# One decoder layer on one core: offsets and negated maxima made by VectorE operations on two tensors instead of operations with a scalar constant

## The chip, the cores and the metric

The kernel runs on one core of a Trainium2 chip. The metric is the device time in microseconds (us) of one execution, lower is better. Engines are named as in the profile: PE (TensorE matmul), PEld (TensorE weight load), DVE (VectorE), ACT (ScalarE), POOL (GpSimd), SP (SyncE).

## The reference

A pre-normalised transformer layer on x of shape 4 x 1024 x 512: sparse attention, then a mixture of experts.

```
x = x + attn(layernorm(x), ...)      # 16 heads, 409 routed keys per head
x = x + ffn(layernorm(x), ...)       # 64 experts, 6 chosen per token, and a shared expert

layernorm(x) = (x - mean) / sqrt(var + 1e-5)
logits  = xf @ gate_w.T
scores  = softmax(logits)
gate_vals, idx = top_k(scores, 6)
```

The change touches three small computations in it. Two are the offset -mean / sqrt(var + eps) of each of the two layer norms; ScalarE computes rs * x + offset for a row. The third is the negated maximum of a token's 64 gate logits, the bias of the softmax's exp.

## The kernel before

The kernel is a chain of five blocks, each ended by a barrier of all engines. Their tiles are named by a letter: a (`normalise_and_route`), b (`project_and_rank`), c (`attend`), d (`project_out_and_route`) and f (`feed_forward`). The order of the work in each block is written out by hand for every engine, and semaphores join them. An engine does its instructions in that order.

**Block a** walks over 8 halves n of 512 rows, each of four 128-row tiles j. For a half:

- DVE takes statistics (`take_stats`, L221 and L224), ACT takes the root of the variance (`root`, L262), DVE its reciprocal `a_rs` (L228) and the offset `a_offset` (L230); both lie in `invert`.
- Three of the four tiles are normalised by ACT (`normalise`, L268), which waits for the offset. The fourth is normalised by POOL (L200, one tensor with two per-partition scalars: the mean and `a_rs`). POOL waits only for the reciprocal (`inverted`), not for the offset.
- PE transposes the normalised tiles (L320), ACT copies them out as a high part (L299), DVE makes the low part (L237, `take_low`), and PE multiplies both by the router's weights.
- From the third half on, ACT and POOL also split a quarter of the QKV weights (`qkv_high`, L64, and `qkv_low`, L69). POOL's `qkv_low` for n stands right behind its tile of half n, and so ahead of its tile of the next one.

In the loop DVE does `take_low(n)`, `invert(n + 2)`, `take_stats(n + 3)`; ACT copies half n, splits a weight, writes logits, then `normalise(n + 2)` and `root(n + 3)`.

**Block d** walks over 8 halves too, with ten steps. POOL adds the bias to the four tiles of x (L1375) when x has landed. DVE adds the projected attention (L1290), takes statistics, then the reciprocal (L1298) and `d_offset` (L1300) of the half before; ACT normalises its four tiles (L1397), and PE transposes them (L1454). Two steps later DVE ranks the gate logits and makes `d_nmax` (L1318), which ACT's exp (L1406) takes.

Of the kernel before, what the change touches and what calls it, by code (L numbers as in the profile page):

```python
# [11 lines left out]
P = 128  # L12
# [114 lines left out]
def normalise_and_route(nc, t, qkv, ahead, xt, cs, wide, region, over_sixth, over_seventh):  # L127

    BLOCKS, SLOTS, BANKS = Transposed.BLOCKS, 4, 6
    BY_SCALAR = 3  # L130
    with ExitStack() as ctx:
        used = []

        def sem(name):
            used.append(ctx.enter_context(nc.semaphore(name)))
            return used[-1]
# [7 lines left out]
        mv = region("a_mv", [P, SLOTS, 4, 2])  # L144
        sd = region("a_sd", [P, SLOTS, 4])
        rs = region("a_rs", [P, SLOTS, 4])
        offset = region("a_offset", [P, SLOTS, 4])
        eps = region("a_eps", [P, 1])
        warm = region("a_warm", [P, 1])
        br = region("a_br", [HEADS, 1])  # L150
# [3 lines left out]
        ident_in, wr_zeroed, wr_in, br_in, cs_in, wide_in = (sem(f"a_{n}") for n in ("ident_in", "wr_zeroed", "wr_in", "br_in", "cs_in", "wide_in"))  # L154
        first_in = [sem(f"a_first_in{j}") for j in range(4)]
        x_in = [sem(f"a_x_in{s}") for s in range(SLOTS)]
        eps_set, stat_step, aggregated, rooted, inverted, normed = (
            sem(f"a_{n}") for n in ("eps_set", "stat_step", "aggregated", "rooted", "inverted", "normed"))
        offset_set, last_normed = sem("a_offset_set"), sem("a_last_normed")
        wr_high, wr_low = sem("a_wr_high"), sem("a_wr_low")  # L160
        turned_done, xh_done, xl_done = sem("a_turned_done"), sem("a_xh_done"), sem("a_xl_done")
        logits_done, logits_out = sem("a_logits_done"), sem("a_logits_out")
# [5 lines left out]
        def loaded(n):  # L168
            return 16 * (n // SLOTS + (0 if n % SLOTS == 0 else 1))

        @block.sync
        def _(sp):
            for j in range(4):
                sp.dma_start(x[0][:, j], x_dram[0][:, j]).then_inc(first_in[j], 16)
            for n in range(1, SLOTS):
                sp.dma_start(x[n][:], x_dram[n]).then_inc(x_in[n], 16)
            qkv.load(sp, [t["wq"], t["wk"], t["wv"]])
            for n in range(BLOCKS):
                if n + SLOTS < BLOCKS:

                    sp.wait_ge(turned_done, KD * (n + 1))
                    sp.dma_start(x[n % SLOTS][:], x_dram[n + SLOTS]).then_inc(x_in[n % SLOTS], 16)
                if n == SLOTS - 1:
                    sp.dma_start(cs[:], t["cs"].rearrange("j p a c -> p j a c")).then_inc(cs_in, 16)
                    at = 0
                    for bias in (t["bq"], t["bk"], t["bv"]):
                        sp.dma_start(wide[:, at:at + bias.shape[0]], bias.rearrange("(o n) -> o n", o=1).broadcast_to([P, bias.shape[0]])).then_inc(wide_in, 16)
                        at += bias.shape[0]
                sp.wait_ge(logits_out, n + 1)
                sp.dma_start(t["lg"][n // 2, :, n % 2 * HALF:(n % 2 + 1) * HALF], lg[:]).then_inc(ahead.lg_stored, 16)  # L190
            sp.wait_ge(wide_in, 48)
            sp.wait_ge(cs_in, 16)
# [15 lines left out]
        @block.vector  # L208
        def _(dve):
            def take_stats(n):  # L210
                s = n % SLOTS
                if n >= SLOTS:

                    dve.wait_ge(normed, BY_SCALAR * (n - SLOTS + 1))
                    dve.wait_ge(last_normed, n - SLOTS + 1)
                for j in range(4):
                    if n == 0:
                        dve.wait_ge(first_in[j], 16)
                    elif j == 0:
                        dve.wait_ge(x_in[s], loaded(n))  # L220
                    nc.vector.bn_stats(stats[:, s, j], x[s][:, j]).then_inc(stat_step, 1)  # L221
                for j in range(4):
                    dve.wait_ge(stat_step, 4 * n + j + 1)
                    nc.vector.bn_aggr(mv[:, s, j], stats[:, s, j]).then_inc(aggregated, 1)  # L224

            def invert(n):
                dve.wait_ge(rooted, n + 1)
                nc.vector.reciprocal(rs[:, n % SLOTS], sd[:, n % SLOTS]).then_inc(inverted, 1)  # L228
                dve.wait_ge(inverted, n + 1)
                nc.vector.scalar_tensor_tensor(out=offset[:, n % SLOTS], in0=mv[:, n % SLOTS, :, 0], scalar=-1.0, in1=rs[:, n % SLOTS],  # L230
                                               op0=ALU.mult, op1=ALU.mult).then_inc(offset_set, 1)

            def take_low(n):
                for k in range(KD):
                    at = KD * n + k
                    dve.wait_ge(xh_done, at + 1)
                    nc.vector.tensor_tensor(xt.low[n][:, k], turned[at % BANKS][:], xt.high[n][:, k].bitcast(F32), ALU.subtract).then_inc(xl_done, 1)  # L237

            nc.vector.memset(eps[:], EPS).then_inc(eps_set, 1)
            take_stats(0)  # L240
            invert(0)
            take_stats(1)
            invert(1)
            dve.wait_ge(wr_high, 1)
            nc.vector.tensor_tensor(wrl[:], wr[:], wrh[:].bitcast(F32), ALU.subtract).then_inc(wr_low, 1)
            for n in range(BLOCKS):
                take_low(n)
                if n == 0:
                    take_stats(2)
                if n + 2 < BLOCKS:  # L250
                    invert(n + 2)
                if n + 3 < BLOCKS:
                    take_stats(n + 3)
# [891 lines left out]
def project_out_and_route(nc, t, wo, ahead, half0, region):  # L1145
# [4 lines left out]
    with ExitStack() as ctx:  # L1150
        sb = region
        sem = lambda name: ctx.enter_context(nc.semaphore(name))
# [5 lines left out]
        zero = sb("d_zero", [P, ROW])  # L1158
# [10 lines left out]
        mv = sb("d_mv", [P, 4, 2])  # L1169
        sd = sb("d_sd", [P, 4])  # L1170
        rs = sb("d_rs", [P, 4])
        offset = sb("d_offset", [P, 4])
        xt = sb("d_xt", [P, 2, KD, HALF])
        lt = sb("d_lt", [P, HALF])
        lg = sb("d_lg", [P, 4, EXPERTS])
        best = sb("d_best", [P, 4, 8])
        at = sb("d_at", [P, 4, 8], U32)
        nmax = sb("d_nmax", [P, 4])
# [10 lines left out]
        consts, zeroed = sem("d_consts"), sem("d_zeroed")  # L1189
        att_in = [half0.att_in, sem("d_att_in")]  # L1190
        x_in = [half0.x_in, sem("d_x_in")]
        wide_in, biased, offset_set = sem("d_wide_in"), sem("d_biased"), sem("d_offset_set")
        later_high, later_low, projected, added, stat, aggregated = (sem(f"d_{n}") for n in ("later_high", "later_low", "projected", "added", "stat", "aggregated"))
        rooted, inverted, normed, turned, xt_done = (sem(f"d_{n}") for n in ("rooted", "inverted", "normed", "turned", "xt_done"))
        gated, gate_out, lt_turned, ranked, nmax_done = (sem(f"d_{n}") for n in ("gated", "gate_out", "lt_turned", "ranked", "nmax_done"))
# [82 lines left out]
        def _(dve):  # L1278
# [15 lines left out]
            def normalise(n):  # L1294
                dve.wait_ge(rooted, n + 1)
                if n:
                    dve.wait_ge(normed, 4 * n)
                nc.vector.reciprocal(rs[:], sd[:]).then_inc(inverted, 1)  # L1298
                dve.wait_ge(inverted, n + 1)
                nc.vector.scalar_tensor_tensor(out=offset[:], in0=mv[:, :, 0], scalar=-1.0, in1=rs[:], op0=ALU.mult, op1=ALU.mult).then_inc(offset_set, 1)  # L1300

            def rank(b, u, n, first):

                dve.wait_ge(lt_turned, n + 1)
                if first:
                    dve.wait_ge(consts, 48)
                if not first:

                    dve.wait_ge(row_done, 4 * n)
                    dve.wait_ge(order_turned, n)  # L1310
                nc.vector.tensor_copy(lg[:], pl[:].rearrange("p (j e) -> p j e", j=4)[:, :, 0:EXPERTS]).then_inc(ranked, 1)
                dve.wait_ge(ranked, 1)
                for j in range(4):
                    nc.vector.max(best[:, j], lg[:, j]).then_inc(ranked, 1)
                for j in range(4):
                    dve.wait_ge(ranked, j + 2)
                    nc.vector.max_index(at[:, j], best[:, j], lg[:, j]).then_inc(ranked, 1)
                nc.vector.tensor_scalar(nmax[:], best[:, :, 0], -1.0, None, ALU.mult).then_inc(nmax_done, 1)  # L1318
                for j in range(4):
                    dve.wait_ge(ranked, 9 + j)  # L1320

                    nc.vector.tensor_tensor(hit[:], names[:], at[:, j, 0:CHOSEN].rearrange("p (o k) -> p o k", o=1).broadcast_to([P, EXPERTS, CHOSEN]),
                                            ALU.is_equal).then_inc(ranked, 1)
                    dve.wait_ge(ranked, 10 + j)
                    nc.vector.tensor_reduce(mask[:, j], hit[:], AX_X, ALU.add).then_inc(masked, 1)
                    dve.wait_ge(masked, 4 * n + j + 1)
                    nc.vector.tensor_scalar(order[:, j], mask[:, j], left[:, n, j:j + 1], None, ALU.mult).then_inc(order_done, 1)
# [762 lines left out]
```

## Time and profile before

| | us |
|---|---|
| median of 3 runs | 1920.04 |
| lowest and highest | 1914.69, 1923.27 |
| the profiled execution | 1924.22 |
| its span, first to last instruction | 1922.4 |

Each row of a timeline stands for one or several instructions of one line: where it starts, how long it lasts, the engine, the line, what it writes and reads, and in brackets the idle time ahead of it with what ended that. An instruction's stamp is its start; the stamp of the one behind it can lie a little ahead of its end, since an engine takes the next one up while the last is still writing.

### The profile page before, as it was taken

To read this page: it belongs to the slowest core of one execution; us is meant where nothing else is said; L and a number is where in the kernel's file an instruction comes from. 1 tells how busy PE (TensorE), PEld (TensorE's weight loads), DVE (VectorE), ACT (ScalarE), POOL (GpSimd) and SP (SyncE) were. 2 spreads that over 40 slices of the span, in tenths; PEclk is the share of its full clock that TensorE was granted. 3 is DMA by queue.
4 is the path that set the end of the run, shared out by engine and by line. 5 is a ranking of instruction groups with operands and counts; after the bars stand their busy time and mean duration, and the time that the engine had idled before them with its cause. 6 is when DMAs were issued, how large, how long until landed. Compare 5 with 4: busy or idle time off the path is not lost. (4 is left out here: it accounts for less than half of the span.)

```text
span 1922.4 us, 28024 instructions
## 1 busy us (share of the span) xinstructions
PE 1794.2 (93%) x10057; PEld 1384.3 (72%) x10057; DVE 1333.6 (69%) x2349; ACT 1027.1 (53%) x1909; POOL 867.3 (45%) x790
## 2 busy tenths in 40 slices
PE   5899988999999999998994899999999999999997
PEld 4688865555555555546662899999899999989996
DVE  7699856566566556644985886777777777767774
ACT  5555544555555555553664323665566656555653
POOL 3378777666666666433230123333333434334332
PEclk9899997999999999999997899999999999999998
DMA  6155674343343343226875623889798978988884
GB/s 219 32 177 172 204 220 101 91 96 74 89 102 81 81 99 89 60 68 207 298 259 211 178 44 104 260 240 277 241 271 259 282 241 264 271 253 249 267 255 81
DMA packets 169866, 339.68 MB, mean 177 GB/s; under 512 B 22432, under 2 KB 75424, under 8 KB 160096
## 3 DMA queue, kind: packets, MB, share of 16 engines
q1 hardware_dynamic: 143424, 280.09, 46.0%
q0 software_dynamic: 25600, 57.70, 13.9%
q8 instruction: 81, 1.33, 0.3%
q14 instruction: 57, 0.47, 0.1%
q10 hardware_dynamic: 704, 0.10, 0.0%
HBM read 240.32 MB, written 95.19 MB: 175 GB/s over the span
## 5 line engine op out<-in xcount | busy, mean ns | idle before, releaser
L884 DVE TENSOR_REDUCE c_mx<-c_unit 128x2 f32<-128x832 f32 x256 | 253.0, 1020 | 211.4 <-PE c_unit L1046 210.9
L968 ACT ACTIVATE c_e<-c_ps 128x512 f32<-128x512 f32 x416 | 244.7, 602 | 244.4 <-PE c_ps L1060 217.3
L1672 DVE TENSOR_TENSOR f_w_low<-f_raw,f_w_high 128x704 fp32r<-128x704 f32 x256 | 220.7, 909 | 58.1 <-ACT f_w_high L1801 58.1
L853 POOL TENSOR_TENSOR c_es<-c_e 128x512 f32<-128x512 f32 x128 | 166.9, 1328 | 167.9 <-ACT c_e L968 167.9
L1639 POOL DMA_INDIRECT out<-f_y,f_row_at x64 | 120.3, 1880 | 255.1 <-DMA out<-f_y,f_row_at 124.4
L115 POOL DMA_INDIRECT ahead_rows<-kv_scratch,ahead_rowidx x208 | 198.2, 953 | 58.6 <-issue 55.5
L1801 ACT CAST f_w_high<-f_raw 128x704 fp32r<-128x704 f32 x256 | 185.3, 782 | 55.9 <-PE f_up L1877 55.6
L1821 ACT ACTIVATE f_silu<-f_up 128x352 f32<-128x352 f32 x128 | 59.2, 463 | 204.7 <-PE f_up L1877 204.7
L1877 PE MATMUL f_up<-f_sup_high,f_xs_high 128*128 128x352 f32 x512 | 130.4, 337 | 21.4 <-DVE f_sup_low L1662 16.2
L1677 DVE TENSOR_TENSOR f_w_low<-f_raw,f_w_high 128x512 fp32r<-128x512 f32 (+1 forms) x192 | 132.1, 708 | 22.2 <-ACT f_w_high L1809 22.2
L1639 POOL DMA_INDIRECT out<-f_z,f_token_at x32 | 51.3, 1605 | 189.6 <-DMA out<-f_y,f_row_at 131.3
L1877 PE MATMUL f_up<-f_sup_low,f_xs_high 128*128 128x352 f32 x512 | 126.2, 328 | 0.0
L1877 PE MATMUL f_up<-f_sup_high,f_xs_low 128*128 128x352 f32 x512 | 126.0, 328 | 0.0
L1809 ACT CAST f_w_high<-f_raw 128x512 fp32r<-128x512 f32 (+1 forms) x192 | 114.2, 626 | 21.6 <-PE f_py L1914 20.4
L1877 PE MATMUL f_up<-f_w_high,f_xr_high 128*128 128x352 f32 x512 | 125.6, 326 | 0.0
L1877 PE MATMUL f_up<-f_w_high,f_xr_low 128*128 128x352 f32 x512 | 123.8, 323 | 0.0
L1877 PE MATMUL f_up<-f_w_low,f_xr_high 128*128 128x352 f32 x512 | 123.8, 323 | 0.0
L1728 DVE TENSOR_TENSOR f_h<-f_silu,f_up 128x352 f32<-128x352 f32 x128 | 66.3, 518 | 69.5 <-ACT f_silu L1821 68.2
L1624 POOL TENSOR_TENSOR f_xs_low<-f_xraw,f_xs_high 128x512 fp32r<-128x512 f32 x32 | 46.5, 1454 | 138.0 <-ACT f_xs_high L1793 117.7
L1877 PEld LDWEIGHTS f_up<-f_sup_high,f_xs_high 128*128 128x128 f32 x512 | 89.9, 193 | 24.2 <-issue 22.6
L426 POOL TENSOR_TENSOR b_rot<-b_qkc,b_qks 128x256 f32<-128x256 f32 (+1 forms) x120 | 71.4, 617 | 57.9 <-DVE b_qks L520 55.6
L1079 PE MATMUL c_pout<-c_e,c_v 128*32 128x512 f32 x768 | 97.0, 608 | 0.0
(247 smaller groups left out, 4595.9 us busy)
## 6 DMA issues: line engine op xcount, KB each, us to landing
f_raw<-w SPq DMA_DIRECT2D x64, 1408.0 KB, 6.8
f_raw<-w SPq DMA_DIRECT2D x64, 512.0 KB, 7.4
kv_scratch<-b_kvrow SPq DMA_DIRECT2D x32, 512.0 KB, 3.1
f_raw<-w SPq DMA_DIRECT2D x64, 192.0 KB, 8.8
qh_scratch<-b_qh SPq DMA_DIRECT2D x32, 256.0 KB, 2.7
ql_scratch<-b_ql SPq DMA_DIRECT2D x32, 256.0 KB, 2.3
ahead_q<-qh_scratch SPq DMA_DIRECT2D x32, 256.0 KB, 4.2
c_q<-qh_scratch SPq DMA_DIRECT2D x32, 256.0 KB, 4.4
```

What stands on the lines that cost most here:

```text
L115: nc.gpsimd.indirect_dma_start(self.rows[:, g % 2, n], None, t["kv"][0:(g * 4 // HEADS + 1) * S * KV_HEADS], bass.IndirectOffsetOnAxis(sel ...
L426: engine.tensor_tensor(heads(rot[:, u, cols])[:, :, a:a + DH // 2], heads(qkc[:, u, cols])[:, :, a:a + DH // 2], heads(qks[:, u, cols])[:, ...
L853: nc.gpsimd.tensor_tensor(es[:, u, j], e[:, u, j], e[:, u, 4 + j], ALU.add).then_inc(added, 1)
L884: nc.vector.tensor_reduce(mx[:, h, 2 * m:2 * m + 2, j], unit_of("scores", g, h, p)[:, :, 0:SLOTS], AX_X, ALU.max).then_inc(s1_read, 1)
L968: nc.scalar.activation(e[:, tt % 2, n], ps[at % 2][:], ACT.Exp, scale=SCALE).then_inc(exp_done, 1)
L1079: nc.tensor.matmul(pout[head_rows(j), :], v[:, s, j * FULL + c], e[:, tt % 2, 4 * c + j], start=(c == 0), stop=False)
L1639: nc.gpsimd.indirect_dma_start(t["out"], bass.IndirectOffsetOnAxis(rows[:, what[1]:what[1] + 1], 0), source, None, compute_op=ALU.add).the ...
L1672: nc.vector.tensor_tensor(w13[1][:, at], raw13[:, r % 2, k], w13[0][:, at].bitcast(F32), ALU.subtract).then_inc(w13_low, 1)
L1677: nc.vector.tensor_tensor(w2[1][rows, at], raw2[rows, r % 2, c], w2[0][rows, at].bitcast(F32), ALU.subtract).then_inc(w2_low, 1)
L1801: nc.scalar.copy(w13[0][:, chunk % RING13], raw13[:, r % 2, k]).then_inc(w13_high, 1)
L1809: nc.scalar.copy(w2[0][rows, chunk % RING2], raw2[rows, r % 2, c]).then_inc(w2_high, 1)
L1877: done = nc.tensor.matmul(up[i % 2][:, part, 0:INTER], x, w[:, cols], start=first, stop=last)
```

## The change

Where one operation with the constant -1 made the offset, `-1 * mean * rs`, two stand now: `shift = mean * rs`, a wait on a new semaphore, and `offset = zero - shift`, with a tile of zeros as the first tensor. In block a the zeros are a new tile, set once ahead of the first statistics; in block d they are the first four columns of a tile of zeros that was there. `d_nmax` becomes `zero - best` instead of `best * -1`. No other instruction is changed, and none changes its place.

```diff
 # block a
+        shift = region("a_shift", [P, SLOTS, 4])
+        zero = region("a_zero", [P, 4])
...
                 nc.vector.reciprocal(rs[:, n % SLOTS], sd[:, n % SLOTS]).then_inc(inverted, 1)
                 dve.wait_ge(inverted, n + 1)
-                nc.vector.scalar_tensor_tensor(out=offset[:, n % SLOTS], in0=mv[:, n % SLOTS, :, 0], scalar=-1.0, in1=rs[:, n % SLOTS],
-                                               op0=ALU.mult, op1=ALU.mult).then_inc(offset_set, 1)
+                nc.vector.tensor_tensor(shift[:, n % SLOTS], mv[:, n % SLOTS, :, 0], rs[:, n % SLOTS], ALU.mult).then_inc(shifted, 1)
+                dve.wait_ge(shifted, n + 1)
+                nc.vector.tensor_tensor(offset[:, n % SLOTS], zero[:], shift[:, n % SLOTS], ALU.subtract).then_inc(offset_set, 1)
...
             nc.vector.memset(eps[:], EPS).then_inc(eps_set, 1)
+            nc.vector.memset(zero[:], 0.0).then_inc(eps_set, 1)
+            dve.wait_ge(eps_set, 2)
             take_stats(0)
 # block d
+        shift = sb("d_shift", [P, 4])
...
                 nc.vector.reciprocal(rs[:], sd[:]).then_inc(inverted, 1)
                 dve.wait_ge(inverted, n + 1)
-                nc.vector.scalar_tensor_tensor(out=offset[:], in0=mv[:, :, 0], scalar=-1.0, in1=rs[:], op0=ALU.mult, op1=ALU.mult).then_inc(offset_set, 1)
+                nc.vector.tensor_tensor(shift[:], mv[:, :, 0], rs[:], ALU.mult).then_inc(shifted, 1)
+                dve.wait_ge(shifted, n + 1)
+                nc.vector.tensor_tensor(offset[:], zero[:, 0:4], shift[:], ALU.subtract).then_inc(offset_set, 1)
...
-                nc.vector.tensor_scalar(nmax[:], best[:, :, 0], -1.0, None, ALU.mult).then_inc(nmax_done, 1)
+                nc.vector.tensor_tensor(nmax[:], zero[:, 0:4], best[:, :, 0], ALU.subtract).then_inc(nmax_done, 1)
```

## Rows read from the trace of the kernel before

**Rows 1.** Two tiles' instructions: count, least, median and greatest duration in ns.

```profile
L230 DVE SCALAR_TENSOR_TENSOR a_offset<-a_mv,a_rs x8: 161/1206/2276, 8.7 to 59.8; 128x4 f32<-128x4 f32 x8
...
L1318 DVE TENSOR_SCALAR d_nmax<-d_best x8: 149/623/657, 915.0 to 1037.2; 128x4 f32<-128x4 f32 x8
```

**Rows 2.** Timeline, block a, a full turn of the loop.

```profile
51.25 0.17 DVE L228 RECIPROCAL a_rs<-a_sd 128x4 f32<-128x4 f32 x1
51.30 2.40 POOL L69 TENSOR_TENSOR qkv_low<-a_qkv_raw,qkv_high 128x1024 fp32r<-128x1024 f32 x1 [3.92 <-ACT qkv_high L64]
51.45 2.27 DVE L230 SCALAR_TENSOR_TENSOR a_offset<-a_mv,a_rs 128x4 f32<-128x4 f32 x1
...
53.65 2.46 DVE L221 BATCH_NORM_STATS2 a_stats<-a_x 128x6 f32<-128x512 f32 x4
53.69 2.07 POOL L200 TENSOR_SCALAR a_x<-a_x,a_mv,a_rs 128x512 f32<-128x512 f32 x1
53.75 2.23 ACT L268 ACTIVATE a_x<-a_x,a_offset,a_rs 128x512 f32<-128x512 f32 x3 [1.98 <-DVE a_offset L230]
56.03 0.35 DVE L224 BATCH_NORM_AGGREGATE a_mv<-a_stats 128x2 f32<-128x6 f32 x4
...
57.22 2.48 DVE L237 TENSOR_TENSOR xt_low<-a_turned,xt_high 128x512 fp32r<-128x512 f32 x4 [0.84 <-ACT xt_high L299]
...
59.62 0.17 DVE L228 RECIPROCAL a_rs<-a_sd 128x4 f32<-128x4 f32 x1
```

**Rows 3.** Timeline, block a, the first statistics and the first half's offset.

```profile
3.71 1.47 DVE L221 BATCH_NORM_STATS2 a_stats<-a_x 128x6 f32<-128x512 f32 x2 [2.83 <-DMA a_x<-x]
...
8.48 0.18 DVE L228 RECIPROCAL a_rs<-a_sd 128x4 f32<-128x4 f32 x1 [0.36 <-ACT a_sd L262]
8.69 0.16 DVE L230 SCALAR_TENSOR_TENSOR a_offset<-a_mv,a_rs 128x4 f32<-128x4 f32 x1
8.76 2.08 POOL L200 TENSOR_SCALAR a_x<-a_x,a_mv,a_rs 128x512 f32<-128x512 f32 x1 [7.49 <-DVE a_rs L228]
...
10.12 0.70 DVE L221 BATCH_NORM_STATS2 a_stats<-a_x 128x6 f32<-128x512 f32 x1 [1.27 <-DMA a_x<-x]
```

**Rows 4.** Timeline, block a, right behind the second half's offset.

```profile
13.58 2.58 POOL L200 TENSOR_SCALAR a_x<-a_x,a_mv,a_rs 128x512 f32<-128x512 f32 x1 [2.73 <-DVE a_rs L228]
13.59 0.70 DVE L245 TENSOR_TENSOR a_wrl<-a_wr,a_wrh 128x512 fp32r<-128x512 f32 x1
```

**Rows 5.** Timeline, block b: DVE and POOL, both with two SBUF tensors.

```profile
240.15 0.58 DVE L544 TENSOR_TENSOR b_early_key<-b_early_key,b_late_key 64x409 f32<-64x409 f32 x1
240.53 0.79 POOL L445 TENSOR_TENSOR b_qkc<-b_kvrow,cs 128x256 f32<-128x256 f32 x1 [1.42 <-ACT b_kvrow L591]
240.76 1.00 DVE L546 TENSOR_TENSOR b_early_key<-b_early_key,b_won 64x409 f32<-64x409 f32 x1
```

**Rows 6.** Groups of DVE: busy us, mean ns of one, idle time before.

```profile
L1662 DVE TENSOR_TENSOR f_sup_low<-f_raw,f_sup_high 128x704 fp32r<-128x704 f32 x8 | 6.6, 886 | 9.8 <-ACT f_sup_high L1781 9.8
...
L1300 DVE SCALAR_TENSOR_TENSOR d_offset<-d_mv,d_rs 128x4 f32<-128x4 f32 x8 | 3.5, 432 | 0.3
...
L1667 DVE TENSOR_TENSOR f_sdown_low<-f_raw,f_sdown_high 128x512 fp32r<-128x512 f32 x4 | 2.6, 687 | 1.4 <-ACT f_sdown_high L1787 1.4
```

**Rows 7.** Timelines, block d: offsets with POOL at work or about to be.

```profile
910.63 2.54 POOL L1375 TENSOR_TENSOR first_x<-first_x,d_wide 128x512 f32<-128x512 f32 x2 [17.39 <-DMA first_x<-x]
910.65 1.30 DVE L1300 SCALAR_TENSOR_TENSOR d_offset<-d_mv,d_rs 128x4 f32<-128x4 f32 x1
...
967.44 0.16 DVE L1300 SCALAR_TENSOR_TENSOR d_offset<-d_mv,d_rs 128x4 f32<-128x4 f32 x1
967.51 1.29 POOL L1375 TENSOR_TENSOR d_x<-d_x,d_wide 128x512 f32<-128x512 f32 x1 [13.60 <-DMA d_x<-x]
```

**Rows 8.** Waits in block d: how long in all, how often, the longest.

```profile
PE d_pt L1454 <- ACT d_xrow L1397: 8.2, 6, 5.1
...
ACT d_xrow L1397 <- DVE d_offset L1300: 6.2, 8, 1.6
```

More of the change, by code:

```diff
@@ L158, in normalise_and_route @@
             sem(f"a_{n}") for n in ("eps_set", "stat_step", "aggregated", "rooted", "inverted", "normed"))
-        offset_set, last_normed = sem("a_offset_set"), sem("a_last_normed")
+        shifted, offset_set, last_normed = sem("a_shifted"), sem("a_offset_set"), sem("a_last_normed")
         wr_high, wr_low = sem("a_wr_high"), sem("a_wr_low")
@@ L1191, in project_out_and_route @@
         x_in = [half0.x_in, sem("d_x_in")]
-        wide_in, biased, offset_set = sem("d_wide_in"), sem("d_biased"), sem("d_offset_set")
+        wide_in, biased, shifted, offset_set = sem("d_wide_in"), sem("d_biased"), sem("d_shifted"), sem("d_offset_set")
         later_high, later_low, projected, added, stat, aggregated = (sem(f"d_{n}") for n in ("later_high", "later_low", "projected", "added", "stat", "aggregated"))
```

## The prediction

> **What bounds the kernel now.** The change touches microseconds in a kernel of 1900, so the shares of busy time say little. I read what each changed instruction takes, then the timeline around it, to see what it waits for and who waits for it. The tiles' own view comes first: the offset of block a works on 4 columns and takes 161 ns at least, but 2276 at most and 1206 in the median [rows 1]. Something holds half of the eight back. The timeline shows what [rows 2]: at 51.45 DVE takes up the offset while POOL runs `qkv_low` (51.30, for 2.40 us), and the offset ends at 53.72, 0.02 us behind POOL's end at 53.70. The same picture stands at four halves. In the other four POOL's own tile starts 0.07 us behind the offset's stamp, and the offset takes 0.16 [rows 3].
>
> Block a is one serial ring. From one reciprocal (51.25) to the next (59.62) are 8.37 us: offset (ends 53.72), statistics (until 56.38), ACT's root and high copy, four low parts (57.22 to 59.70), reciprocal [rows 2]. ACT's normalisation waits for the offset too and ends (55.98) before its root. DVE works in order, so whatever delays the offset delays the statistics behind it, and the whole ring by as much. A barrier ends the block, so the delay reaches the end of the kernel.
>
> In block d, PE is the busy engine, but it waits for ACT's normalised tiles six times, 8.2 us in all [rows 8], 5.1 of them in the last step. ACT waits for the offset in each of the eight steps. So a later offset is a later PE there as well.
>
> **The change, part by part.** *The memset of zeros and its wait* stand where DVE waits 2.83 us for the first x [rows 3]. That wait hides it; without it the cost would be one operation of 4 columns, 0.2 us.
>
> *The first operation (`shift`)* has the inputs, place and waits of the old one. I give it the old duration: 0.16 us free, or until POOL is done. Its bounds: it can't take less than 0.15, the 149 ns of the shortest 4-column operation [rows 1]; a two-tensor operation without a constant might not be held by POOL, which is a rival below.
>
> *The second operation (`offset`)* is the new cost. Where nothing holds it, it costs a start-to-start step of two dependent small operations: 8.48 to 8.69, 0.21 us [rows 3]. What holds it is decided by POOL, because POOL's tile waits only for the reciprocal and starts between the two DVE operations. Halves 0 to 3: the second operation would be stamped at 8.69 + 0.21 = 8.90, and POOL's tile is stamped 8.76 and lasts until 10.84 [rows 3].
>
> Does a POOL tile with per-partition scalars hold a DVE operation with two SBUF tensors? No row shows DVE behind L200. The reverse is shown: behind the second offset stands a DVE operation with two SBUF tensors, `a_wrl` (its wait was long over). It runs undisturbed in 0.70, and L200 takes 2.58 instead of 2.08 [rows 4]. So the two exclude each other. The size tells who asks when. DVE streams a column in (886 - 687) / (704 - 512) = 1.04 ns [rows 6], so 512 columns occupy 0.53 us. `a_wrl` is stamped 0.01 behind L200 and cost it 0.50. Hence L200 began to ask as if it were a DVE operation stamped 0.01 + 0.53 - 0.50 = 0.04 behind its own stamp. The new operation comes 0.14 behind it: POOL is first. I take it to hold until its end, as `qkv_low` does. Then offset ends at 10.84 + 0.02 = 10.86 instead of 8.85, 2.01 us later. The bounds of this cost are 0.21 (DVE slips in) and 2.01 per half.
>
> The Trainium skill ("SBUF — State Buffer", "Who interferes with whom") has it that a DVE instruction with two SBUF inputs and a GpSimd instruction that reads SBUF exclude each other, and that the one that comes second waits for the whole of the first. Rows 4 and the 2.27 us of rows 2 agree; by that rule the cost is 2.0 us, and without it 0.2.
>
> Halves 4 to 7: `shift` ends at 53.72 as the old offset did, POOL's next tile is stamped 53.69, and the second DVE operation would be stamped 0.03 behind the end of the one it waits for (8.66 to 8.69), at 53.75 [rows 2, 3]. That is 0.06 behind POOL's stamp, against the 0.04 found above: POOL is first again, but by 0.02 us, which is the weak place of this sum. If so the offset ends at 53.69 + 2.07 + 0.02 = 55.78, 2.06 us later.
>
> Sum of block a: the first half counts only in part, since DVE waited for x until 10.12 in any case [rows 3], and now goes on at 10.87: 0.75. Halves 1 to 3: 2.01 x 3 = 6.0. Halves 4 to 7: 2.06 x 4 = 8.2. Together 15.0 us. Nothing gives it back: SP's loads of x were there long before (statistics at 53.65 follow the offset at once), and ACT, PE and POOL's `qkv_low` keep their distances in the ring.
>
> *Block d.* The same two operations, with POOL's bias additions as the other party: four in a row, 1.25 us apart (2.54 for two, the second overlapping) [rows 7]. Three of the eight offsets found POOL at work, as the one at 910.65 that took 1.30; together the eight took 3.5 us where 8 x 0.16 are 1.3, so 2.2 us were spent behind POOL [rows 6, 7]. In these three the next addition is stamped about 0.06 ahead of its end, so the second operation, 0.03 behind that end, is second again and waits for one more addition: 1.23 us each. At 967.44 the offset went first and POOL started at 967.51; the second operation (967.65) waits until 968.80: 1.2 us. The other four offsets have no addition at work or beginning within 0.21 us: 0.21 each. Sum 3 x 1.23 + 1.2 + 4 x 0.21 = 5.7 us, and PE, which waits for these tiles, passes it on. Bounds: 8 x 0.21 = 1.7 if POOL never comes first, and 8 x 1.25 = 10 if x always lands at the wrong moment.
>
> *The negated maximum* keeps its place: 149 ns free, and 623 in the median when an addition runs [rows 1]. A two-tensor operation takes 161, and waits in the same way; 8 x 0.01 us. DVE's next operation has two SBUF tensors and would wait for POOL in any case. Nothing.
>
> **The sum.** 15.0 + 5.7 = 20.7 us. Against the profiled execution's own 1924.2 that is 1944.9. It lay 4.2 us above the median of the runs, so the forecast is 1941 us, 1.1% slower. This kernel's measurement tells about 0.5% (9.6 us) from no change.
>
> **Rivals.**
> - *POOL is first only where it has 0.1 us to spare* (halves 0 to 3 and block d), and DVE slips in behind `qkv_low`. Speaks for it: the margin of 0.02 us. Against: the sign. Block a: 0.75 + 6.0 + 4 x 0.2 = 7.6; with block d 13.3: 1933 us.
> - *DVE slips in everywhere*, since a POOL tile with per-partition scalars may read late or hold briefly. For: L200 takes 2.08 where an addition of the same size takes 1.25, so part of it may be no reading. Against: the 0.50 of `a_wrl` fixes the asking at 0.04. Price 8 x 0.21 x 2 = 3.4 us: 1923, no measurable change. It decides from the point where L200 asks more than 0.14 us behind its stamp.
> - *The constant was what POOL held back*, so operations on two tensors run free. Saved: 4 x 2.11 in block a and the 2.2 of block d, 10.6; added 3.4: 7.2 us faster, 1913, still within 0.5%. Against: in block b a two-tensor DVE operation takes 1.00 beside POOL and the same shape 0.58 without [rows 5], and `a_wrl` met POOL too. It decides if such operations weren't held.
> - *Dearer than counted*: additions of block d meet more offsets, up to 4 us more: 1945 to 1950.
>
> **How the numbers follow.** Full cost 0.54, half cost 0.24, no cost 0.13, gain 0.04, dearer 0.05. The range takes in full and half cost and the near part of the dearer: 1928 to 1946. Slower by over 0.5%: 0.54 + 0.05 + most of the half case (13.3 us is near the bound), 0.78. Same: 0.13 + 0.03 + 0.04 = 0.20. Faster: 0.02, a gain with luck.
>
> **What would show it.** Right: the second operation of block a lasts about 2.1 us eight times, ending 0.02 behind L200; the ring grows from 8.37 to 10.4 us at the late halves; block b starts 15 us later; `shift` is 0.16 four times and 2.27 four times. In block d four of the second operations take over 1 us. Wrong: a second operation of 0.16 beside a running L200, which ends later instead; or `shift` at 0.16 beside `qkv_low`.

## The result

The changed kernel takes 1925.6 us in the median of 12 runs (1917.2 to 1944.1), the kernel before 1914.3 in as many (1907.8 to 1923.3). The ratio is 1.0062, with a 95% interval of 1.004 to 1.0084: slower, by 0.6%. In a second series it was 1.0037 (1.0015 to 1.0058), 1925.3 us against 1917.6. The forecast was 1941 us and the range 1928 to 1946: the direction was right, the size nearly twice what was measured (20.7 us against 11.3). Part of the gap to 1941 is its starting point, since the 1920.04 of three runs became 1914.26 with more.

The tile views of the changed kernel answer to [rows 1] (least, median and greatest duration in ns). Line numbers are those of the changed kernel.

```profile
L232 DVE TENSOR_TENSOR a_shift<-a_mv,a_rs x8: 161/1210/2271, 8.6 to 61.7; 128x4 f32<-128x4 f32 x8
...
L234 DVE TENSOR_TENSOR a_offset<-a_zero,a_shift x8: 161/181/199, 8.8 to 64.0; 128x4 f32<-128x4 f32 x8
...
L1306 DVE TENSOR_TENSOR d_shift<-d_mv,d_rs x8: 161/164/1221, 903.0 to 1038.9; 128x4 f32<-128x4 f32 x8
...
L1308 DVE TENSOR_TENSOR d_offset<-d_zero,d_shift x8: 161/164/1211, 903.2 to 1039.1; 128x4 f32<-128x4 f32 x8
...
L1326 DVE TENSOR_TENSOR d_nmax<-d_zero,d_best x8: 145/149/641, 926.1 to 1053.7; 128x4 f32<-128x4 f32 x8
```

In block a the first operation repeats what the old one did, 161 to 2271 ns. The second one never takes more than 199 ns. In block d it takes up to 1211. The negated maximum is as it was, 145 free and 641 behind an addition.

The timeline of the first half answers to [rows 3].

```profile
8.41 0.18 DVE L230 RECIPROCAL a_rs<-a_sd 128x4 f32<-128x4 f32 x1 [0.36 <-ACT a_sd L267]
8.62 0.16 DVE L232 TENSOR_TENSOR a_shift<-a_mv,a_rs 128x4 f32<-128x4 f32 x1
8.69 2.09 POOL L202 TENSOR_SCALAR a_x<-a_x,a_mv,a_rs 128x512 f32<-128x512 f32 x1 [7.42 <-DVE a_rs L230]
8.82 0.16 DVE L234 TENSOR_TENSOR a_offset<-a_zero,a_shift 128x4 f32<-128x4 f32 x1
```

POOL's tile was under way for 0.13 us when DVE took up the second operation, and DVE ran through it in 0.16. The forecast had it wait until 10.86. Right behind the second half's offset stands `a_wrl`, the two-tensor operation of [rows 4]:

```profile
14.22 2.08 POOL L202 TENSOR_SCALAR a_x<-a_x,a_mv,a_rs 128x512 f32<-128x512 f32 x1 [3.43 <-DVE a_rs L230]
...
14.43 1.11 DVE L250 TENSOR_TENSOR a_wrl<-a_wr,a_wrh 128x512 fp32r<-128x512 f32 x1
```

In the kernel before, stamped 0.01 us behind POOL's tile, it took 0.70 and the tile 2.58. Here it is stamped 0.21 behind, takes 1.11, and the tile takes 2.08. In `after_again` it is 1.10 and 2.08. So POOL's tile does hold a DVE operation with two SBUF tensors that comes 0.21 us behind it, but for 0.4 us and not to its end. The ring of a late half answers to [rows 2]:

```profile
52.95 0.17 DVE L230 RECIPROCAL a_rs<-a_sd 128x4 f32<-128x4 f32 x1
53.01 2.38 POOL L69 TENSOR_TENSOR qkv_low<-a_qkv_raw,qkv_high 128x1024 fp32r<-128x1024 f32 x1 [4.15 <-ACT qkv_high L64]
53.15 2.26 DVE L232 TENSOR_TENSOR a_shift<-a_mv,a_rs 128x4 f32<-128x4 f32 x1
55.37 2.08 POOL L202 TENSOR_SCALAR a_x<-a_x,a_mv,a_rs 128x512 f32<-128x512 f32 x1
55.44 0.20 DVE L234 TENSOR_TENSOR a_offset<-a_zero,a_shift 128x4 f32<-128x4 f32 x1
...
61.54 0.17 DVE L230 RECIPROCAL a_rs<-a_sd 128x4 f32<-128x4 f32 x1
```

From reciprocal to reciprocal are 8.59 us, 0.22 more than before, where the forecast had 2.06 more. In block d the timeline shows what the forecast described, answering to [rows 7]:

```profile
920.61 3.78 POOL L1383 TENSOR_TENSOR first_x<-first_x,d_wide 128x512 f32<-128x512 f32 x3 [17.43 <-DMA first_x<-x]
920.69 1.22 DVE L1306 TENSOR_TENSOR d_shift<-d_mv,d_rs 128x4 f32<-128x4 f32 x1
921.95 1.21 DVE L1308 TENSOR_TENSOR d_offset<-d_zero,d_shift 128x4 f32<-128x4 f32 x1
923.08 0.68 DVE L1296 TENSOR_TENSOR first_x<-d_po,first_x 128x512 f32<-128x512 f32 x1
923.19 0.82 ACT L1405 ACTIVATE d_xrow<-d_x,d_offset,d_rs 128x512 f32<-128x512 f32 x1 [2.80 <-DVE d_offset L1308]
```

The first operation waits for one addition, the second for the next, and ACT for both. The waits of block d (us in all, how often, longest) went up at the two places of [rows 8], 8.2 to 11.8 and 6.2 to 8.8:

```profile
PE d_pt L1462 <- ACT d_xrow L1405: 11.8, 5, 5.3
...
ACT d_xrow L1405 <- DVE d_offset L1308: 8.8, 8, 2.8
```

The profiled spans, 1922.4 and 1942.3, differ by 19.9 us, which looks like the 20.7 of the forecast and isn't. The table gives the length of each block in the profiled execution of each kernel, from its first instruction to the first of the next block (for f, to the end of the span). The kernels are those of the next section. The profiled execution of `before_again` counts as a slow run (1935.7 us, at a granted clock of 0.971 like the others) and is left out of its ratio.

| us | a | b | c | d | f |
|---|---|---|---|---|---|
| before | 75.1 | 209.1 | 590.5 | 172.2 | 874.9 |
| before_again | 75.4 | 209.2 | 604.4 | 172.7 | 871.4 |
| after | 77.4 | 209.2 | 598.1 | 178.6 | 878.3 |
| after_again | 76.8 | 206.4 | 603.3 | 179.0 | 871.3 |
| a_only | 76.1 | 206.4 | 604.0 | 174.0 | 874.9 |
| d_offsets_only | 74.0 | 209.2 | 584.9 | 178.1 | 874.6 |
| quiet_before | 74.2 | 209.3 | 586.2 | 171.5 | 869.4 |
| quiet_after | 75.8 | 206.4 | 584.7 | 177.4 | 871.2 |
| probe_behind_offset | 89.3 | 206.4 | 593.3 | 175.8 | 868.5 |
| three_steps | 80.3 | 209.2 | 601.7 | 181.2 | 867.4 |
| pool_two_tensors | 80.5 | 209.3 | 606.2 | 180.9 | 873.7 |
| low_behind_tile | 66.0 | 207.9 | 590.3 | 172.0 | 874.3 |
| low_behind_mv_psum | 65.8 | 209.3 | 606.9 | 170.4 | 867.6 |
| quiet_best | 65.9 | 208.0 | 584.7 | 171.9 | 877.1 |

### The profile page after: what moved, and what is told of

It reads as the page before. It is cut to its first block and busy times, and to the rows that moved or that the text cites. A ratio compares the mean times of both kernels' runs of the same rounds, so it can differ in the third digit from the quotient of the medians.

```text
span 1942.3 us, 28042 instructions
## 1 busy us (share of the span) xinstructions
PE 1799.6 (93%) x10057; PEld 1389.9 (72%) x10057; DVE 1349.4 (69%) x2366; ACT 1027.6 (53%) x1909; POOL 865.8 (45%) x790
## 5 line engine op out<-in xcount | busy, mean ns | idle before, releaser
L889 DVE TENSOR_REDUCE c_mx<-c_unit 128x2 f32<-128x832 f32 x256 | 253.5, 1020 | 212.6 <-PE c_unit L1051 211.6
L1640 POOL DMA_INDIRECT f_scratch<-xrow_scratch,f_row_at x64 | 84.3, 1318 | 29.5 <-issue 16.7
```

The costliest lines, as they stand in the source:

```text
L889: nc.vector.tensor_reduce(mx[:, h, 2 * m:2 * m + 2, j], unit_of("scores", g, h, p)[:, :, 0:SLOTS], AX_X, ALU.max).then_inc(s1_read, 1)
L1640: nc.gpsimd.indirect_dma_start(xe[:, r % 3], None, t["xrow"], bass.IndirectOffsetOnAxis(row_at[:, r:r + 1], 0)).then_inc(gathered[r % 3], 16)
```

## The experiments

**Is the difference of 20 us between the profiles the change's?** `before_again` and `after_again` are the two kernels once more, with no edit.

> The kernel before, unchanged, timed and profiled once more. Theory S (scatter): the profiled executions of before and after differ by 19.9 us, of which blocks c and f, whose code is the same in both, hold 7.6 and 3.4 us; this second profile of the same code then shows blocks c and f some us away from 590.5 and 874.9 as well, while block a repeats 75.1 within 0.5. Theory T (the change reaches further than its blocks): blocks c and f repeat within 1 us. Ratio 1.000 within 0.003 by both.

> The changed kernel once more. Theory S: block a 77.4 within 0.5, block d between 176 and 181, block c anywhere from 588 to 600; ratio 1.004 to 1.006, that is 7 to 12 us. Theory T: block c again 598, block f again 878, ratio 1.010. The second operation beside POOL's tile with two per-partition scalars takes 0.16 again, beside an addition of block d up to 1.25.

Ratios 0.9978 (0.9957 to 1.000) and 1.0037 (1.0015 to 1.0058). Block c, whose code is the same in both, took 604.4 us in the kernel before this time, 14 more than in the first profile. `a_only` and `d_offsets_only`, with the same code there, have 604.0 and 584.9. So the theory of scatter holds: 11 of the 19.9 us between the first two profiles lie in blocks c and f, whose lengths move as much between profiles of the same code (f by 3.5 in the kernel before, by 7.0 in the changed one). Blocks a and d repeat within 1 us. The second operation was as short again in block a, and 1.21 us twice in block d.

Block b takes 206.4 us in four of the seven kernels with the new form in block a and 209.1 to 209.3 in all four with the old form and the old order. Where it takes 206.4, its mean granted clock is 0.99 instead of 0.97. No run tells whether the change or chance does this.

**Which block pays?** `a_only` is block a of the changed kernel with block d of the one before. `d_offsets_only` has the new offsets of block d alone:

```diff
 # d_offsets_only: block a and nmax as before, block d:
-                nc.vector.scalar_tensor_tensor(out=offset[:], in0=mv[:, :, 0], scalar=-1.0, in1=rs[:], ...)
+                nc.vector.tensor_tensor(shift[:], mv[:, :, 0], rs[:], ALU.mult).then_inc(shifted, 1)
+                dve.wait_ge(shifted, n + 1)
+                nc.vector.tensor_tensor(offset[:], zero[:, 0:4], shift[:], ALU.subtract).then_inc(offset_set, 1)
```

> The change in block a alone (offset by two operations on two tensors, tile of zeros); block d is that of before. If the second operation costs only its own step, block a is 75.1 + 2.2 = 77.3 us and the ratio 1.001 (0.2 us times 8 and some for the set-up). If the whole loss lay here, 1.006.

> The change of the offsets in block d alone; block a and the negated maximum are those of before. If each second operation that meets an addition waits for one more (1.2 us, in 2 to 4 of 8 steps) and the others cost 0.2, block d is 172.2 + 4 to 6 us and the ratio 1.002 to 1.003. If most of the loss lies here, 1.005. If nothing, PE's wait was hidden: 1.000.

Ratios 1.0017 (0.9994 to 1.0039) and 1.0021 (1.0001 to 1.0041). Each is at the edge of what the runs can tell, so the blocks' lengths decide. With the old form block a took 75.1, 75.4, 74.0 and 74.2 us (before, before_again, d_offsets_only, quiet_before; mean 74.7), with the new one 77.4, 76.8, 76.1 and 75.8 (mean 76.5): 1.8 us. Block d took 172.2, 172.7, 174.0 and 171.5 (mean 172.6) with the old form, and 178.6, 179.0, 178.1 and 177.4 (mean 178.3) with the new one: 5.7 us. Block d pays three quarters of it. The forecast had the shares the other way round.

Three later kernels have the new form in block d too, with 175.8, 181.2 and 180.9 us, and `low_behind_tile` the old one, with 172.0; with them block d's difference is 6.2. The two blocks' 7.5 us is close to the 7.7 between the medians of the second series and leaves some 4 of the first one's 11.3 without a place.

**How long does POOL's tile hold DVE?** The probe puts ten more operations behind each offset of block a, one every 0.2 us. It ran once, in 1935.9 us; only its trace is used.

```diff
+                for _ in range(10):
+                    if n in (0, 1, 4, 5):
+                        nc.vector.tensor_tensor(probe[:], zero[:], shift[:, n % SLOTS], ALU.subtract).then_inc(probed, 1)
+                    else:
+                        nc.vector.scalar_tensor_tensor(out=probe[:], in0=mv[:, n % SLOTS, :, 0], scalar=-1.0, in1=rs[:, n % SLOTS], ...)
+                    # and a wait for it
```

> The changed kernel with ten further operations of DVE behind each offset of block a, each waiting for the one ahead, so that one of them is taken up every 0.2 us while POOL's tile with two per-partition scalars runs: in halves 0, 1, 4 and 5 two-tensor operations, in 2, 3, 6 and 7 the old form with two tensors and the constant. Their results are used by nothing. Theory L (POOL asks late, after reading its scalars): the first one or two take 0.16, one after them waits until POOL's end, 1.4 to 1.8 us. Theory N (this kind of POOL tile never holds a DVE operation on two SBUF tensors for its length): all eighty take 0.16 to 0.2, and POOL's tile grows by little. The form with a constant behaves as the other by both; if the constant mattered, halves 2, 3, 6 and 7 would differ.

The tile view of the probes, and the timeline of one half:

```profile
L239 DVE TENSOR_TENSOR a_probe<-a_zero,a_shift x40: 161/163/589, 9.7 to 57.8; 128x4 f32<-128x4 f32 x40
L241 DVE SCALAR_TENSOR_TENSOR a_probe<-a_mv,a_rs x40: 161/162/588, 24.7 to 79.7; 128x4 f32<-128x4 f32 x40
```

```profile
9.49 2.09 POOL L204 TENSOR_SCALAR a_x<-a_x,a_mv,a_rs 128x512 f32<-128x512 f32 x1 [8.22 <-DVE a_rs L232]
9.61 0.17 DVE L236 TENSOR_TENSOR a_offset<-a_zero,a_shift 128x4 f32<-128x4 f32 x1
9.69 2.35 DVE L239 TENSOR_TENSOR a_probe<-a_zero,a_shift 128x4 f32<-128x4 f32 x10
```

Neither theory stands as written. In every half exactly one probe is long, the first, with 575 to 589 ns; the other nine take 161 to 166. POOL's tile goes on for another 1.3 us behind the first, and seven of the nine start in that time. In the row shown the first lasts from 9.69 to 10.27, so it ends 0.78 behind POOL's stamp (the other nine make up the rest of the 2.35).

POOL's tile holds DVE, but only in a stretch. It begins behind 0.12 (the offset at 9.61 goes free) and not later than 0.20 behind its stamp (the probe at 9.69 doesn't); over all eight halves the latest free one is at 0.13 and the earliest held one at 0.19. The held probe ends at 0.78. It takes 0.16 when free, and `a_wrl`, which takes 0.70 when free, ended 1.32 behind the stamp in the changed kernel; 0.78 - 0.16 and 1.32 - 0.70 both give an estimate of 0.62 for the point where POOL lets go. The tile's length stays at 2.07 to 2.09. The two forms, with and without a constant, are held alike: the constant is not what POOL holds back.

`three_steps` moves the offset itself into that stretch, with one more dependent operation ahead of it:

```diff
+                nc.vector.tensor_tensor(again[:, n % SLOTS], zero[:], shift[:, n % SLOTS], ALU.add).then_inc(againd, 1)
+                dve.wait_ge(againd, n + 1)
-                nc.vector.tensor_tensor(offset[:, n % SLOTS], zero[:], shift[:, n % SLOTS], ALU.subtract).then_inc(offset_set, 1)
+                nc.vector.tensor_tensor(offset[:, n % SLOTS], zero[:], again[:, n % SLOTS], ALU.subtract).then_inc(offset_set, 1)
```

> The changed kernel with one more dependent two-tensor operation between the first and the second in block a (the first result plus zeros), so that the one that makes the offset comes 0.33 us behind POOL's stamp instead of 0.13. Theory: POOL's tile reads from about 0.2 to 0.75 behind its stamp and holds DVE for that alone; the last operation then takes 0.45 to 0.5 and not 2. Each half costs 0.2 + 0.3 more, block a 4 us more than in the changed kernel, the ratio about 1.007. Rival (the tile never holds): 0.16, 1.6 us more.

```profile
8.86 2.09 POOL L204 TENSOR_SCALAR a_x<-a_x,a_mv,a_rs 128x512 f32<-128x512 f32 x1 [7.59 <-DVE a_rs L232]
8.98 0.16 DVE L236 TENSOR_TENSOR a_again<-a_zero,a_shift 128x4 f32<-128x4 f32 x1
9.18 0.46 DVE L238 TENSOR_TENSOR a_offset<-a_zero,a_again 128x4 f32<-128x4 f32 x1
```

The timeline shows the offset held from 9.18 to 9.64, again 0.78 behind POOL's stamp. Block a took 80.3 us, 3.8 more than the mean of the new form, against 4 expected; the ratio is 1.0056 (1.0033 to 1.0078).

**Does the form of POOL's operation decide?** In `pool_two_tensors` POOL squares the row, an operation with two tensor inputs (the same row twice), so a fourth of the rows carry other numbers from there on. It ran once, in 1953.0 us; only its trace is used.

```diff
-  nc.gpsimd.tensor_scalar(rows, rows, mv[:, n % SLOTS, j, 0:1], rs[:, n % SLOTS, j:j + 1], ALU.subtract, ALU.mult)
+  nc.gpsimd.tensor_tensor(rows, rows, rows, ALU.mult)
```

> The changed kernel, with POOL's tile in block a made by an operation on two tensors (it squares the row instead of normalising it, so a fourth of the rows carry other numbers from there on) instead of one tensor with two per-partition scalars. Theory: the form of POOL's operation decides. It takes 1.25 us as the additions of block d do, and the second DVE operation, 0.13 behind its stamp, waits until its end: about 1.15 in each half, block a about 7 us longer than the changed kernel's 77. Rival (what decides is only how late DVE comes): 0.16 again, block a shorter.

```profile
9.12 1.03 POOL L202 TENSOR_TENSOR a_x<-a_x 128x512 f32<-128x512 f32 x1 [7.84 <-DVE a_rs L230]
9.26 0.91 DVE L234 TENSOR_TENSOR a_offset<-a_zero,a_shift 128x4 f32<-128x4 f32 x1
```

```profile
L234 DVE TENSOR_TENSOR a_offset<-a_zero,a_shift x8: 905/934/965, 9.3 to 67.9; 128x4 f32<-128x4 f32 x8
```

The second operation, 0.15 behind POOL's stamp, now waits to POOL's end (10.15) and takes 0.91. In the late halves it comes 0.09 behind the stamp, where beside the tile with scalars it goes free (0.13 still does), and takes 0.96. So the form decides: two tensors hold DVE to the end and nearly from the stamp, one tensor with scalars for a stretch of its time. The ring grew by 0.71 to 0.78 us at each of its last six turns. Block a took 80.5 us and not 84: POOL's operation lasted 1.03 us instead of the 1.25 I had assumed, which is some 1.8 us in eight halves; the rest was not taken apart.

**Taking the wait away where it was.** If POOL's subtraction holds the offset and its tile doesn't, their order costs the kernel before 2.1 us in four halves.

```diff
-                if 3 <= n < 3 + KD:
-                    qkv.take_low(pool, nc.gpsimd, n - 3)
+                if 4 <= n < 4 + KD:
+                    qkv.take_low(pool, nc.gpsimd, n - 4)
```

> The kernel before, with POOL's qkv_low one place later in block a: behind POOL's tile of the next half instead of ahead of it. The offset in halves 4 to 7 then meets POOL's tile with per-partition scalars and not the subtraction of two tensors. If POOL's subtraction holds DVE and the tile doesn't: offset 0.16 in all eight, the ring 8.37 less 2.1 at four halves, block a 75.1 - 8.4 = 67 us, ratio 0.996. If the tile holds it as well: no gain.

```profile
47.76 0.16 DVE L230 SCALAR_TENSOR_TENSOR a_offset<-a_mv,a_rs 128x4 f32<-128x4 f32 x1
47.84 2.07 POOL L200 TENSOR_SCALAR a_x<-a_x,a_mv,a_rs 128x512 f32<-128x512 f32 x1 [1.89 <-DVE a_rs L228]
48.06 2.48 DVE L221 BATCH_NORM_STATS2 a_stats<-a_x 128x6 f32<-128x512 f32 x4
49.88 2.35 POOL L69 TENSOR_TENSOR qkv_low<-a_qkv_raw,qkv_high 128x1024 fp32r<-128x1024 f32 x1
```

All offsets take 0.16, the subtraction lies beside the statistics and the low parts, and block a takes 66.0 us, 8.7 less than the mean of the old form. The ratio is 0.9966 (0.9945 to 0.9986).

For block d, `low_behind_mv_psum` adds to this that the means and variances lie in a PSUM bank:

```diff
-        mv = sb("d_mv", [P, 4, 2])
+        mv = ctx.enter_context(nc.psum_tensor("d_mv", [P, 4, 2], F32))
```

> The kernel before with qkv_low behind POOL's tile in block a, and with block d's means and variances in a free PSUM bank, so that its offset operation has one SBUF tensor. Theory: a DVE operation with one SBUF tensor and one in PSUM isn't held, all eight take 0.16 (before: 3.5 us in all, now 1.3), block d loses 0.5 to 2 us; with block a's 9 us the ratio is 0.994 to 0.996. Rival (the constant is what makes it wait): offsets of about 1 us stay.

```profile
L1300 DVE SCALAR_TENSOR_TENSOR d_offset<-d_mv,d_rs x8: 161/161/161, 899.2 to 1028.6; 128x4 f32<-128x4 f32 x8
```

With one SBUF tensor no offset waits, though four of the eight are stamped while an addition runs, and with the same constant. The negated maximum, which reads one SBUF tensor and writes another with a constant between, is still held in this kernel, 622 to 644 ns five times. So one tensor less isn't by itself what frees an operation. Block d took 170.4 us, 2.2 less than the mean of the old form; in `quiet_best` below, with the same edit, it took 171.9 against 172.0 in `low_behind_tile`, so a gain of the block is not shown. The ratio is 0.9958 (0.9932 to 0.9985), which is that of `low_behind_tile` within its interval.

**Where the scatter comes from.** In block c, DVE copies inverse sums from SBUF to SBUF, spread over 512 columns, 32 times. Its tile view in the kernel before (590.5 us in block c), in `before_again` (604.4) and in `d_offsets_only` (584.9) tells little, since its median hardly moves. PE's wait for it over the whole span does, 5.7, 12.7 and 2.2 us:

```profile
L904 DVE COPY c_wide<-c_inv x32: 427/992/2258, 334.2 to 872.1; 128x512 f32<-128x512 f32 x32
...
PE c_psm L1113 <- DVE c_wide L904: 5.7, 6, 1.2
```

```profile
L904 DVE COPY c_wide<-c_inv x32: 427/996/2681, 336.2 to 886.5; 128x512 f32<-128x512 f32 x32
...
PE c_psm L1113 <- DVE c_wide L904: 12.7, 11, 1.5
```

```profile
PE c_psm L1113 <- DVE c_wide L904: 2.2, 3, 1.2
```

The same copy takes 0.43 us free. Beside POOL's additions of the exponentials (two tensors) it takes about 1.0 when it waits for one of them, and 2.25 or more when it waits for a second in a row. Of the 32, 4, 10 and 1 took 2.2 us or more in these three profiles. The waits cover 7.0 of the 13.9 us between the first two, and 3.5 of the 5.6 to the third. Two kernels, the one before and the changed one, got another form, a maximum over one element:

```diff
-                nc.vector.tensor_copy(wide[:].rearrange("p (c o) -> p c o", o=DH),
-                                      inv[:].rearrange("p (c o) -> p c o", o=1).broadcast_to([P, 4 * MQ, DH])).then_inc(widened, 1)
+                nc.vector.tensor_reduce(wide[:].rearrange("p (c o) -> p c o", o=DH),
+                                        inv[:].rearrange("p (c o q) -> p c o q", o=1, q=1).broadcast_to([P, 4 * MQ, DH, 1]), AX_X, ALU.max).then_inc(widened, 1)
```

> The kernel before, with the copy that spreads the inverse sums in block c (c_wide from c_inv, SBUF to SBUF, 32 times) made by a maximum over one element instead. Theory: the copy takes 0.43 us free and 1.0 or 2.25 behind a POOL addition, and the number of 2.25s (1 to 11 of 32) is what makes block c scatter between 585 and 604 us. A reduction isn't held: all 32 take about 0.7, c_wide sums to 22 us instead of 26 to 39, block c comes to 575 to 585, the time scatters less, ratio about 0.993. Rival: block c scatters from something else, and the ratio is 1.00.

> The changed kernel with the same edit in block c. With that scatter gone the change is to be read from this median against that of the one before it: by the trace 1.9 us in block a and 5.5 in block d, together 7 to 8 us. Rival (the loss of 11 to 12 us between the medians is real): 11 us or more.

```profile
L904 DVE TENSOR_REDUCE c_wide<-c_inv x32: 686/687/689, 335.0 to 866.9; 128x512 f32<-128x512 f32 x32
```

All 32 take 0.69 now, and block c is 586.2, 584.7 and (below) 584.7 us in the three kernels that have it.

The clock is the rival, since block c's mean granted clock moved too, from 0.963 to 0.978. Five profiles have 0.974: with 0, 4, 4, 10 and 13 long copies (`quiet_before`, `before`, `low_behind_tile`, `after`, `three_steps`) block c took 586.2, 590.5, 590.3, 598.1 and 601.7, which is 1.0 to 1.2 us for each long copy. The five profiles of 603 to 607 us have 10 to 14 long copies and a clock of 0.963 to 0.970; that part beyond 1.2 us a copy goes with the lower clock, and what lowered it is open.

The gain in the median, 0.9988 (0.9974 to 1.0002), is not clear of nothing on that chip. `quiet_after` has 1.0049 (1.0032 to 1.0066), 1922.9 us against the 1912.6 of `quiet_before`: 10.3 us, between the two expectations. The blocks a and d account for 1.6 + 5.9 = 7.5 of it; the profiles don't show the other 3, since their spans differ by only 4.9 (block b was 2.9 shorter in `quiet_after`).

**All three together.**

> All three edits: qkv_low behind POOL's tile, block d's means in PSUM, block c's copy as a maximum over one element. By the medians so far 0.9966 and 0.9988 together: 0.995 or lower, 1905 us or less, and less scatter; block a 66, block c 585, block d 171. Rival: the gain in block a is taken back by a later load or by block b, ratio 0.998.

1904.4 us against 1927.3 of the kernel before in the same series, 0.9882 (0.9857 to 0.9907), and its runs lie between 1899 and 1910 where those of the kernel before lay between 1916 and 1940. It is the fastest of all. That it gains more than the parts together (0.9958 and 0.9988 in two series) goes with a slower kernel before in this series, 1927 against 1915. This series ran on another chip than the two before it. The three kernels profiled there with the old copy had 12 to 14 long ones (block c 601.7 to 606.9), the two profiled on the chip of `quiet_before` had 4. So the new copy may be worth more there; that was not measured by itself.

## Why the prediction was wrong

- **What bounds the ring of block a, and that a delay of the offset reaches the end of the block: right.** The ring grew by the step of the second operation, 0.22 us in the half shown, and block a by 1.8 us.
- **The first operation as the old one: right**, 161 to 2271 ns against 161 to 2276.
- **"I take it to hold until its end, as `qkv_low` does": this step failed**, with 15.0 us in the sum where 1.8 were measured. The other form of POOL operation was taken as a model: `qkv_low` subtracts two tensors and holds to its end. The tile reads one tensor with two scalars; its hold begins between 0.13 and 0.19 behind its stamp, and a held small operation is done at 0.78, of 2.08 us. Even a second operation that met it would have taken 0.46 (three_steps) and not 2.0.
- **The asking at 0.04 behind the stamp: wrong too.** It was worked out from the 0.50 us that `a_wrl` took from POOL. An operation stamped 0.13 behind went free, and so did those stamped 0.07 behind it in the late halves, at 0.20 instead of 0.16. The working took `a_wrl` to stand in POOL's way for the 0.53 us of its columns alone. With POOL asking at 0.13 to 0.19, the 0.50 it cost POOL would mean that it did so for 0.62 to 0.68 of its 0.70 us. That is an estimate, and no run tested it.
- **The Trainium skill's rule** ("SBUF — State Buffer", "Who interferes with whom", and for the full wait "Summary: rules for kernel authors") gave 2.0 us per half. Its first part, that a DVE instruction with two SBUF inputs and a reading GpSimd instruction exclude each other, is borne out by the probes of 575 to 589 ns. Its second part, that the second one waits until the first is done, is what the two-tensor forms show (0.91 beside 1.03) and the tile with scalars does not. There the measurement decides.
- **Block d: 5.7 us forecast, 5.7 to 6.2 measured, and the agreement is in part luck.** The wait for one more addition is there, 1.21 us, in two of the eight halves of `after` and `after_again`, in four of `d_offsets_only` and in five of `quiet_after`; the forecast had four. But the block is no longer with five such waits (177.4 us) than with two (178.6 and 179.0), so their number doesn't set its length. Two of them and six steps of 0.2 make 3.7 and not 5.7. In `after` most of the rest lies in the step from 998 to 1020 us, 22.0 long against 18.8, where DVE waited 2.3 us for an addition that waited for x, against 1.5 in the kernel before. It fits that a later offset makes a later store, and SP reloads x only behind that store. No run took this apart, and the same step took 20.7 us in two kernels with the old form (`a_only` and `quiet_before`), so where the rest lies stays open.
- **The negated maximum and the zeros at nothing: right**, 145 to 641 ns against 149 to 657.
- **The rivals.** "DVE slips in everywhere" had 0.13 and described block a; it named its condition, a POOL tile that asks more than 0.14 behind its stamp, and the hold begins at 0.13 to 0.19. In block d, beside two-tensor additions, it did not hold. The rival with half the cost fails in the first four halves, where the second operation took 161 to 165 ns. "The constant was what POOL held back" is refuted by the probes.

## What to carry to other kernels

Before a small DVE operation is put on a chain beside POOL, look at what POOL's operation reads and where in it the DVE operation falls: to a DVE operation with two SBUF tensors, a two-tensor POOL operation costs its own rest, and the one with one tensor and scalars cost between nothing and 0.4 us, by when it was met. A split into two dependent operations doubles the chances to be caught, and costs 0.2 us of step even when it isn't. The cheapest cure is the order (POOL's long two-tensor work behind the point where DVE's chain passes), the next is an operand in PSUM, or another form of the operation, as the maximum in place of the copy. A single SBUF tensor is not enough: the copy of block c and the negated maximum read one each and were held. And read a difference of two profiles block by block: here 11 of 20 us lay in code that was the same.

## What the runs showed of the hardware

- A POOL operation with one tensor of 512 columns and two per-partition scalars, 2.08 us long, held DVE operations with two SBUF tensors only in a stretch: those stamped up to 0.13 us behind it went free, those at 0.19 to 0.33 were held, and the small ones among these were done at 0.78. In each half seven more small operations started beside it and took 0.16 each.
- A DVE copy from SBUF to SBUF (128 x 512, float) takes 0.43 us alone, about 1.0 behind one of POOL's two-tensor additions and 2.25 behind two; the same done as a reduction takes 0.69 each time. At one granted clock (0.974) block c grew by 1.0 to 1.2 us for each of the long ones. Over eleven profiles with the same code there it took 584.9 to 606.9.
- A DVE operation on 4 columns with a constant, from one SBUF tensor to another (`d_nmax`), was held by those additions too: 149 ns free and up to 657 behind one.
- A DVE operation with one operand in SBUF and one in PSUM was held in none of eight halves (161 ns each), four of them with an addition at work, where with both in SBUF it was held in three.
